# Three element-wise operations of VectorE cut into pieces of 216 and 256 columns

## The edit

Each of the three operations is cut along its free dimension. The 768 columns of `offs` become three operations of 256, each 432 columns of `pick` two of 216 (four of the eight ranks each), each pair of 512 columns of `pick` four of 256. What is computed, and into which tiles, stays. The semaphore is raised by the last piece of a group, as before by its last operation. The places where `pipeline` can put other instructions are the same.

```diff
+PARTS = 4
...
-                step("offs", tt(offs[:, :, :], const("merge_t").rearrange("p (l t) -> p l t", l=LEVELS),
-                                tri[:, 0:1, :].broadcast_to([P, LEVELS, P]), ALU.mult))
+                for lv in range(0, LEVELS, 2):
+                    last = tt(offs[:, lv:lv + 2, :], const("merge_t").rearrange("p (l t) -> p l t", l=LEVELS)[:, lv:lv + 2, :],
+                              tri[:, 0:1, :].broadcast_to([P, 2, P]), ALU.mult)
+                step("offs", last)
...
+                def miss_late(at, h, r0):
+                    full = [P, 4, NCAND]
+                    return tt(tile(NCAND, at, at + 1)[:, 0, r0:r0 + 4, :], cand[:, 1, h, :].unsqueeze(1).broadcast_to(full),
+                              place[:, h, 8 + r0:12 + r0].unsqueeze(2).broadcast_to(full), ALU.subtract)
...
                     for i in range(2):
-                        last = miss(i, slice(two.start + i, two.start + i + 1), 8, cand[:, 1, :, :], NCAND)
+                        for r0 in (0, 4):
+                            last = miss_late(i, two.start + i, r0)
                     step(f"pick_l{k}", last)
...
-                        full = [P, NKEY // 2, TOPK]
+                        full = [P, NKEY // PARTS, TOPK]
                         yield f"o{i}{2 * k}"
-                        for half in range(2):
-                            a, z = half * NKEY // 2, (half + 1) * NKEY // 2
+                        for part in range(PARTS):
+                            a, z = part * NKEY // PARTS, (part + 1) * NKEY // PARTS
                             last = tt(apart[:, a:z, :], misses[:, i, k, :].unsqueeze(1).broadcast_to(full),
                                       const("key_code", a, z).unsqueeze(2).broadcast_to(full), ALU.add)
                         step(f"miss{i}{k}", last)
```

## The computation

```python
scores, idx = jax.lax.top_k(sim, PK_TOPK)                     # 2 lists of 64 scores, 16 best of each
index = idx[0][..., :, None] + idx[1][..., None, :] * NUM_KEYS
score = scores[0][..., :, None] + scores[1][..., None, :]
final_scores, pk_idx = jax.lax.top_k(score, FINAL_TOPK)       # 16 best of 256 sums
final_indices = jnp.take_along_axis(index, pk_idx, axis=-1)
...
k = jnp.einsum('bnhk,bnhkd->bnhd', softmax(final_scores), keys_table[ind])
v = jnp.einsum('bnhk,bnhkd->bnhd', softmax(final_scores), values_table[ind])
```

## The kernel as it stood

| what | time or share |
|---|---|
| median of 3 runs | 4066.96 us (4061.81 to 4072.34) |
| the profiled execution's own time | 4066.03 us |
| span of the profile | 4064.2 us |
| PE busy | 3544.8 us (87%) |
| POOL busy | 2972.7 us (73%) |
| DVE busy | 2881.1 us (71%) |
| ACT busy | 2746.7 us (68%) |
| DMA | 54 GB/s on the mean |

### Profiler output for the unedited kernel

One profiled execution on the slowest core, in us unless ns is written; L12 is line 12 of the kernel. 1 busy time (PEld: TensorE's weight loads), 2 busy tenths in 40 slices (PEclk: granted clock), 3 DMA queues, 4 the chain that ended last, 5 costly groups with the idle time before them and its releaser, 6 DMA issues.

```text
span 4064.2 us, 70972 instructions
## 1 busy us (share of the span) xinstructions
PE 3544.8 (87%) x21240; PEld 2632.1 (65%) x21240; DVE 2881.1 (71%) x13406; ACT 2746.7 (68%) x7870; POOL 2972.7 (73%) x3079
## 2 busy tenths in 40 slices
PE   9789999998889888889888889888889888889677
PEld 6367776666666666666666666666667656667556
DVE  3577777787677677677677677677677777777561
ACT  4467777777667677667677767677767667767444
POOL 0477777777777777777777777777777777777776
PEclk9689999999999899999899999899999989999788
DMA  3112222222222222222212222212212212212121
GB/s 114 31 51 53 53 54 54 54 53 53 54 53 53 53 53 54 54 53 54 54 52 54 54 53 54 54 52 54 54 53 54 54 53 54 54 54 53 52 53 50
DMA packets 108450, 220.14 MB, mean 54 GB/s; under 512 B 55769, under 2 KB 56193, under 8 KB 107553
## 3 DMA queue, kind: packets, MB, share of 16 engines
q0 software_dynamic: 98304, 201.52, 18.9%
q1 hardware_dynamic: 9760, 14.08, 1.1%
HBM read 214.36 MB, written 1.05 MB: 53 GB/s over the span
## 4 chain that ended last, share of the span: by engine, by line
POOL 39%; PE 21%; issue 15%; DVE 12%; ACT 10%; DMA 1%; DVEq 0%; POOLq 0%; SPq 0%; ACTq 0%
POOL got L754 39%; PE bank L1061 5%; PE bank L842 3%; ACT diag L1306 2%; PE bank L825 2%; PE bank L1038 2%; ACT L1092 1%; DVE dist L1731 1%; DMA got<-in_table,rows 1%; PE bank L828 1%; DVE pick L1727 1%; PE bank L1016 1%; ACT d_exp L1285 1%; DVE d_w L1765 1%; PE bank L772 1%
## 5 line engine op out<-in xcount | busy, mean ns | idle before, releaser
L754 POOL DMA_INDIRECT got<-in_table,rows x3072 | 2971.5, 967 | 1081.4 <-issue 923.1
L1306 ACT ACTIVATE diag<-cst,weight 128x128 f32<-128x128 f32 x3072 | 944.7, 393 | 1.8 <-PE bank L1061 1.1
L1061 PE MATMUL bank<-diag,got 128*128 128x128 f32 x6144 | 793.6, 292 | 29.7 <-DMA got<-in_table,rows 21.5
L1061 PEld LDWEIGHTS bank<-diag,got 128*128 128x128 f32 x6144 | 762.7, 206 | 52.7 <-issue 30.4
L1038 PE MATMUL bank<-d_w,tab 128*128 128x128 f32 x4096 | 645.4, 282 | 0.5 <-DVE d_w L1765 0.5
L1765 DVE SCALAR_TENSOR_TENSOR d_w<-bank,d_exp 128x256 f32<-128x256 f32 x1024 | 422.6, 421 | 256.8 <-ACT d_exp L1285 110.5
L1038 PEld LDWEIGHTS bank<-d_w,tab 128*128 128x128 f32 x4096 | 552.9, 196 | 13.1 <-issue 0.8
L1285 ACT ACTIVATE d_exp<-bank 128x256 f32<-128x256 f32 x1024 | 378.1, 376 | 182.9 <-PE bank L1018 182.2
L1016 PE MATMUL bank<-d_top,sel 128*128 128x512 bf16 x1024 | 400.2, 391 | 112.5 <-DVE d_w L1765 112.3
L842 PE MATMUL bank<-h,conv_w 128*128 128x512 f32 (+2 forms) x1024 | 342.5, 483 | 9.5 <-DVE h L1429 6.8
L825 PE MATMUL bank<-wave,conv_w 25*128 25x512 f32 x248 | 170.7, 774 | 177.3 <-DVE normed L1389 166.0
(11 more groups left out here) (307 smaller groups left out, 6489.6 us busy)
## 6 DMA issues: line engine op xcount, KB each, us to landing
got<-in_table,rows POOLq DMA_INDIRECT x3072, 2.5
tab<-in_table SPq DMA_DIRECT2D x2, 2048.0 KB, 16.5
got<-in_pairs SPq DMA_DIRECT2D x1, 2048.0 KB, 8.8
wave<-in_x SPq DMA_DIRECT2D x32, 50.0 KB
cst<-in_consts SPq DMA_DIRECT2D x1, 1059.0 KB, 7.2
mlp<-in_mw SPq DMA_DIRECT2D x1, 1024.0 KB, 9.5
out_h<-res_o SPq DMA_DIRECT2D x32, 32.0 KB
conv_w<-in_w SPq DMA_DIRECT2D x1, 512.0 KB, 3.9
```

The costliest lines, as they stand in the source:

```text
L754: pool.indirect_dma_start(got[:, g, k, :], None, table, bass.IndirectOffsetOnAxis(ap=rows[:, h * TOPK + k:h * TOPK + k + 1], axis=0)).then ...
L1061: last = mm(kvt_ps, got[:, j % NGB, k, :], diag[:, j % NDG, k, :], start=k == 0, stop=k == TOPK - 1)
L1306: last = a(diag[:, (b * NG + h) % NDG, k, :], const("ident"), ACT.Copy, scale=weight[:, b % 2, h, k:k + 1])
```

## Expected

POOL's gathers, stretched by VectorE instructions with two SBUF operands, were taken as the bound. 4066.0 us - 30.9 of stretch + 1.6 at the start = 4036.7, put at 4036 us; range 4022 to 4052.

## On the chip

Change in run time: -0.69%.

The changed kernel took 4038.8 us (median of 4 runs, 4037.1 to 4039.5) where the kernel before took 4066.6; the ratio is 0.9931, 95% interval 0.9918 to 0.9945: 28 us faster, 0.7%. The forecast was 4036.

A forecast was written before the change was run, and what follows sets the result against it.

The forecast's parts named there:

- POOL is the bound: Line 754's gathers: from 391.2 us POOL runs gather behind gather, 96 of them, 122.1 us an item.
- The stretches, by the law: Line 754's gathers lengthened by VectorE instructions with two SBUF operands: 71.5 us in all, cut by 33.0, 30.9 after 391.2 us.
- the law: An instruction streaming for w us stretches gathers, which start every 1.25 us, by w x w/2.5 on average.
- Let in between two pieces: A waiting gather gets in when the streaming VectorE piece ends, though another follows; at 256 columns a piece blocks 266 ns.
- The rival that a row shuts the gather out: No-change rival: POOL cannot get in between four instructions in a row and waits for the group; 4068 us, 6%.
- VectorE's cost and its cover: Added pieces cost VectorE 1.35 us an item, 43 us in all, hidden behind POOL's slower pace.
- VectorE's new pace: Spacing of VectorE's `rows` hand-overs to POOL: from about 113 us to 114.4 at most, below POOL's 121.1.
- The start: Up to 391.2 us POOL waits for VectorE, so 38 added pieces cost 0 to 3.2 us; 1.6 taken.
- VectorE held by gathers: Slower rival: each new boundary lets a gather in and VectorE's next piece waits, up to 0.944 us; 4175 us, 5%.

## Looking back

### Why the prediction was right

- *POOL is the bound.* Right. POOL gained 29.0 us from item 2 on, the span 26.6.
- *The stretches, by the law.* 71.5 - 33.0 = 38.5 us were to be left over all gathers, 24.9 of them beside the three lines and 13.6 beside all others; in the rows it is (184.3 + 2756.6) - 2900.0 = 40.9. The longest fell to 1381 ns, between the 1210 and 1475 that were named. The gain of 30.9 us measured 29.0. Line by line the sum was less exact, and some of its closeness is luck. With each stretched gather put down to the line that streamed when it read, the three lines held 61.7 us before, not 57.9, and hold 27.9, not 24.9: 33.8 went, for the 33.0 forecast. The other lines were taken as unchanged at 13.6; they held 9.8 and now hold 13.0, 2.4 of the growth beside the 512 columns of line 1438, which 12 gathers met instead of 6. The law misses by up to some 20% a line here, and by 25% at the uncut 1024 columns.
- *Let in between two pieces.* Right at 216 and 256 columns, and the step that carried the forecast. The rival that a row shuts the gather out was given 6% as a matter of rows of four; it happened there in none of 178 cases; it is true of rows of 16 pieces of 64 columns, from about the seventh piece on.
- *VectorE's cost and its cover.* Forecast 43 us busy, measured 35.5; the pieces took 421 and 375 ns, not the 425 and 383 that were taken from other lines. VectorE's new pace was put at 114.4 us at most; its hand-overs of items 2 to 4 are now at

```profile
393.58 0.23 DVE L1569 TENSOR_TENSOR rows<-rowf,cst 128x64 uint32<-128x64 f32 x1
...
506.95 0.22 DVE L1569 TENSOR_TENSOR rows<-rowf,cst 128x64 uint32<-128x64 f32 x1
...
622.37 0.23 DVE L1569 TENSOR_TENSOR rows<-rowf,cst 128x64 uint32<-128x64 f32 x1
```

  113.4 and 115.4 us apart, 114.4 on the mean, and POOL's is 3634.3/30 = 121.1, as forecast. Its wait for gathers was to fall to 110 us and fell to 119.3.
- *The start.* 1.6 us were taken out of 0 to 3.2; it is 2.4.
- *VectorE held by gathers* did not come as that rival priced it, 944 ns a boundary: the pieces of 256 columns took 421 ns on the mean, for the 425 of the row that stood for them. A trace of it is there: 26 of the 512 pieces of 256 columns and 4 of the 384 of 216 took 26 to 66 ns more than the median, 1.1 us in all, each where a gather had just got in. The kernel before has it too, in 18 of the 192 `pick` of 432 columns, a line that the prediction did not look at for this.

The rule of the Trainium skill ("SBUF — State Buffer", "Who interferes with whom") that a VectorE instruction with two SBUF inputs contends with a GpSimd instruction that reads SBUF is borne out by the runs with one operand and with one in PSUM. Its inference in the same section, that a `tensor_tensor` leaves the making of descriptors alone, does not hold for these gathers, which read their row numbers from SBUF: 31 us went with the second operand of line 1727. That it is the reading of the row numbers that waits, about 0.13 us after the start, is my inference; no run here tells it from another part of the gather's work.

### What to carry to other kernels

Where GpSimd's indirect gathers set the pace, look at the spread of their durations, and lay the long ones beside VectorE's instructions with both operands in SBUF. Put one operand in PSUM, or cut such instructions to some 128 to 256 columns, as long as VectorE has slack for the boundaries. Do not cut to 64 columns in an unbroken row of 16: there a gather that comes after about the sixth piece waits for the row's end.

### What the runs showed of the hardware that was not expected

- A gather that waits gets in at the end of the streaming piece at 216 to 512 columns (369 of 370 stretches of 20 ns and more). In an unbroken row of 16 pieces of 64 columns it does so, or gets in at once, in the first six pieces (216 of 216 in two kernels), and waits for the row's end if it reads in the eighth or a later one ahead of the last (189 of 189), up to 1.3 us; one memset of 59 ns behind every second piece restores it (44 of 44).
- The median gather is 944 ns in some executions and 947 in others of the same kernel (the changed one: 944 and 947); 3072 x 3 ns, an estimate, is 9 us of this kernel. The chip alone does not set it, since 944 and 947 both came on one chip, though from different kernels.
